# A four-layer attention and FFN kernel: another order of one stage's transfer queue, and a power in five pieces

## What was changed

The transfer queue of the stage is written in another order: the query weights of group 1 are asked for at the start of the stage and those of group g + 2 inside group g; the weights of the following FFN and of layer 3 are asked for inside group 0, behind the query weights of group 2. The power over the keys' variances (64 columns) is taken in five pieces: group 0; groups 1 and 2; 3 and 4; 5 and 6; 7.

```diff
--- before.py
+++ after.py
@@ -1341,11 +1341,8 @@
     with nc.Block() as block:
         @block.sync
         def _(e):
-            e.dma_start(m.wkv3[:, :, :], d.l3_wkv.rearrange("(c p) n -> p c n", p=P)).then_inc(m.l3_par, 16)
-            e.dma_start(m.b3[:, 0:2], d.l3_bq).then_inc(m.l3_par, 16)
-            e.dma_start(m.b3[:, 2:4], d.l3_bk).then_inc(m.l3_par, 16)
-            e.dma_start(m.bv[:, :], d.l3_bv.partition_broadcast(P)).then_inc(m.l3_par, 16)
-            e.dma_start(m.bp[:, :], d.l3_bp.partition_broadcast(P)).then_inc(m.l3_par, 16)
+            weights.load_q(e, 1)
+            weights.load_qx(e, 1)
             for k in range(6, NC):
                 kvx.store(e, k)
             kvx.wait_stored(e, NC)
@@ -1354,26 +1351,41 @@
                 kvx.store(e, k)
             kvx.wait_stored(e, 2 * NC)
             kvx.load_values(e, 0)
-            for i, (src, c) in enumerate(((d.l2f_gate, DC), (d.l2f_up, DC), (d.l2f_down, L2_I // P))):
-                e.dma_start(m.wf3[:, i, :].rearrange("p (c n) -> p c n", c=c),
-                            src.rearrange("(c p) n -> p c n", p=P)).then_inc(m.l2f_w, 16)
-            e.dma_start(m.had[:, :], d.hadamard).then_inc(m.l2f_w, 16)
-            with e.Fori(0, G - 1) as g:
-                n0 = U0 + UNITS * g
-                e.wait_ge(m.l2_qs, g + 1)
-                weights.load_q(e, g + 1)
-                e.wait_ge(m.l2_fill, FILLS * g + V0 + 1)
-                weights.load_kv(e, g + 1)
-                e.wait_ge(m.l2_qxs, g + 1)
-                weights.load_qx(e, g + 1)
+            e.wait_ge(m.l2_fill, V0 + 1)
+            weights.load_kv(e, 1)
+
+            def group(g, queries, first=False):
                 e.wait_ge(m.l2_normed, len(NORMED) * g + len(NORMED))
                 kvx.load_keys(e, g + 1)
                 e.wait_ge(m.l2_wos0, g + 1)
                 weights.load_out(e, g + 1, 0)
+                if queries:
+                    e.wait_ge(m.l2_qs, g + 2)
+                    weights.load_q(e, g + 2)
+                    e.wait_ge(m.l2_qxs, g + 2)
+                    weights.load_qx(e, g + 2)
+                if first:
+                    for i, (src, c) in enumerate(((d.l2f_gate, DC), (d.l2f_up, DC), (d.l2f_down, L2_I // P))):
+                        e.dma_start(m.wf3[:, i, :].rearrange("p (c n) -> p c n", c=c),
+                                    src.rearrange("(c p) n -> p c n", p=P)).then_inc(m.l2f_w, 16)
+                    e.dma_start(m.had[:, :], d.hadamard).then_inc(m.l2f_w, 16)
+                    e.dma_start(m.wkv3[:, :, :], d.l3_wkv.rearrange("(c p) n -> p c n", p=P)).then_inc(m.l3_par, 16)
+                    e.dma_start(m.b3[:, 0:2], d.l3_bq).then_inc(m.l3_par, 16)
+                    e.dma_start(m.b3[:, 2:4], d.l3_bk).then_inc(m.l3_par, 16)
+                    e.dma_start(m.bv[:, :], d.l3_bv.partition_broadcast(P)).then_inc(m.l3_par, 16)
+                    e.dma_start(m.bp[:, :], d.l3_bp.partition_broadcast(P)).then_inc(m.l3_par, 16)
                 e.wait_ge(m.l2_wos1, g + 1)
                 weights.load_out(e, g + 1, 1)
-                e.wait_ge(m.o, n0 + UNITS)
+                e.wait_ge(m.o, U0 + UNITS * g + UNITS)
                 kvx.load_values(e, g + 1)
+                if queries:
+                    e.wait_ge(m.l2_fill, FILLS * (g + 1) + V0 + 1)
+                    weights.load_kv(e, g + 2)
+
+            group(0, True, True)
+            with e.Fori(1, G - 2) as g:
+                group(g, True)
+            group(G - 2, False)
 
         @block.tensor
         def _(e):
@@ -1914,6 +1926,8 @@
                 if last:
                     round_weight(1)
                 else:
+                    if first:
+                        e.wait_ge(m.l2_rstd, measured(1, K0))
                     e.wait_ge(m.l2_normed, len(NORMED) * g + len(NORMED))
                     keys_factors(g + 1)
                     stats(g + 1, QX0)
@@ -1958,20 +1972,21 @@
                 ch(e.tensor_tensor(m.hrs[:, j, :], m.hve[:, j, :], m.mhalf[:, 0:4], ALU.pow))
                 e.tensor_tensor(m.hnb[:, j, :], m.hrs[:, j, :], m.hmean[:, j, :], ALU.mult).then_inc(m.l2_rstd, 1)
 
-            def keys_factors():
+            def keys_factors(gs):
+
+                n = len(gs)
                 e.wait_ge(m.l2_var, KEYS_MEASURED)
-                rstd = m.kfa[:, :, 0, :].rearrange("p g k -> p k g")
-                ch(e.tensor_tensor(rstd, m.ksum[:, 6], m.mhalf[:, 0:L2_GROUPS].unsqueeze(1).to_broadcast([P, NC, L2_GROUPS]),
-                                   ALU.pow))
-                e.tensor_tensor(m.kfa[:, :, 1, :].rearrange("p g k -> p k g"), rstd, m.ksum[:, 4], ALU.mult)\
-                    .then_inc(m.l2_rstd, 1)
+                rstd, nb = (m.kfa[:, gs[0]:gs[-1] + 1, i, :].rearrange("p g k -> p k g") for i in range(2))
+                ch(e.tensor_tensor(rstd, m.ksum[:, 6, :, gs[0]:gs[-1] + 1],
+                                   m.mhalf[:, 0:n].unsqueeze(1).to_broadcast([P, NC, n]), ALU.pow))
+                return e.tensor_tensor(nb, rstd, m.ksum[:, 4, :, gs[0]:gs[-1] + 1], ALU.mult)
 
             def group(g, last, first=False):
                 n0 = U0 + UNITS * g
                 factors(g, QX0)
                 if first:
                     factors(g, QX1)
-                    keys_factors()
+                    keys_factors([0]).then_inc(m.l2_rstd, 1)
                 if not last:
                     e.wait_ge(m.l2_fill, FILLS * g + Q1 + 1)
                     weights.split_query(e, ch, g + 1, Q)
@@ -1983,8 +1998,14 @@
                 if not first:
                     e.wait_ge(m.projected, ONE + n0 - 4)
                     weights.split_out(e, ch, g, 0)
+                if first:
+                    ch(keys_factors([1, 2]))
+                    ch(keys_factors([3, 4]))
                 if not last:
                     factors(g + 1, Q0)
+                    if first:
+                        ch(keys_factors([5, 6]))
+                        ch(keys_factors([7]))
                     factors(g + 1, Q1)
                     factors(g + 1, K0)
                 e.wait_ge(m.projected, ONE + n0)
```

## The computation

```python
def qx(h, w, w_scale, in_scale):             # _fp8_linear_pertensor
    return einsum('bsi,oi->bso', div_clamp_fp8(h, in_scale) * in_scale, w) * w_scale
h = ln(x)
for g in range(8):                           # D = 128 per head
    q, k, v   = heads of qx(h, wq), qx(h, wk), qx(h, wv)     # self attention, 256 keys
    q2        = heads of qx(h, wqx)                          # cross attention
    k2, v2    = heads of context @ w_kv_x.T                  # 512 keys
    q, k, q2, k2 = ln over the 128 of a head (mean, variance, rsqrt(variance + 1e-5))
    out_self  = softmax(q @ k.T / sqrt(128)) @ v
    out_cross = softmax(q2 @ k2.T / sqrt(128)) @ v2
y = fp8_linear(concat of all out_self and out_cross, wproj)
```

## Where the time went without the edit

| | |
|---|---|
| median time | 1071.1 us |
| profiled execution | 1074.49 us, span 1072.4 us, mean granted clock 0.96 |
| TensorE (PE) busy | 940.3 us, 88% |
| VectorE (DVE) busy | 716.4 us, 67% |
| ScalarE (ACT) busy | 581.8 us, 54% |
| GpSimd (POOL) busy | 309.7 us, 29% |
| transfers | 61.32 MB, mean 57 GB/s |

### Its profile

How to read it: one execution, slowest core, us unless ns; L and a number is a source line. 1 busy time by engine, 2 the same in 40 slices (tenths; PEclk the granted TensorE clock), 3 DMA queues, 4 the chain that set the end, 5 groups by cost and what they waited for, 6 DMA issues and landing times. The chain is left out here.

```text
span 1072.4 us, 17784 instructions
## 1 busy us (share of the span) xinstructions
PE 940.3 (88%) x5782; PEld 738.5 (69%) x5798; DVE 716.4 (67%) x1909; ACT 581.8 (54%) x1328; POOL 309.7 (29%) x323
## 2 busy tenths in 40 slices
PE   8899999989998989497979797979797788999888
PEld 5789898977994546266767575758585556545587
DVE  4777777775437568275858585858588887686453
ACT  2556565642223236455857575757676545387233
POOL 3423232145624003425142424242431000000461
PEclk9999999999999999788989898989899999999999
DMA  6100000002304332601110211120200060430120
GB/s 200 40 31 20 30 21 2 1 1 82 95 27 133 109 128 99 225 13 60 30 59 29 59 38 50 39 66 22 78 28 3 7 114 13 113 79 2 51 68 20
DMA packets 59223, 61.32 MB, mean 57 GB/s; under 512 B 6276, under 2 KB 52100, under 8 KB 58756
## 3 DMA queue, kind: packets, MB, share of 16 engines
q1 hardware_dynamic: 59160, 60.50, 18.9%
HBM read 46.69 MB, written 12.22 MB: 55 GB/s over the span
## 5 line engine op out<-in xcount | busy, mean ns | idle before, releaser
L1834 DVE TENSOR_REDUCE sb_nmax<-ps 128x2 f32<-128x512 f32 (+1 forms) x64 | 61.2, 956 | 75.0 <-PE ps L1429 74.9
L1958 POOL TENSOR_TENSOR sb_late_hrs<-sb_late_hve,sb_mhalf 128x4 f32<-128x4 f32 x40 | 41.0, 1024 | 207.1 <-DVE sb_late_hve L1810 207.1
L1650 ACT ACTIVATE sb_prob<-ps,sb_bias 128x512 f32<-128x512 f32 (+1 forms) x128 | 73.2, 579 | 41.6 <-DVE sb_bias L1835 41.1
L1622 ACT ACTIVATE sb_late_qxn<-ps,sb_late_hnb,sb_late_hrs 128x128 f32<-128x128 f32 x160 | 60.3, 463 | 52.6 <-POOL sb_late_hnb L1959 52.6
L1417 PE MATMUL ps<-sb_ident,sb_late_qxn 128*128 128x128 f32 x224 | 37.8, 295 | 56.9 <-ACT sb_late_qxn L1622 56.6
L190 DVE TENSOR_SCALAR sb_prob<-sb_prob,sb_rinv 128x512 f32<-128x512 f32 (+1 forms) x192 | 84.0, 479 | 3.4
L1417 PEld LDWEIGHTS ps<-sb_ident,sb_late_qxn 128*128 128x128 f32 x224 | 27.5, 151 | 75.6 <-ACT sb_late_qxn L1622 71.4
L99 POOL TENSOR_TENSOR sb_rstd<-sb_veps,sb_mhalf 128x4 f32<-128x4 f32 x9 | 9.1, 1009 | 210.0 <-DVE sb_veps L90 210.0
L1429 PE MATMUL ps<-sb_late_kT,sb_late_qxT 128*128 128x512 f32 x128 | 63.9, 623 | 6.4 <-ACT sb_prob L1650 5.5
L459 ACT ACTIVATE sb_l_probTa<-ps 128x512 fp32r<-128x512 f32 x64 | 34.7, 595 | 62.4 <-PE ps L201 62.4
L224 PE MATMUL ps<-sb_late_probT,sb_late_v 128*128 128x256 f32 x256 | 60.8, 380 | 0.7 <-ACT sb_late_outb L1667 0.7
(11 more groups left out here) (427 smaller groups left out, 2857.5 us busy)
## 6 DMA issues: line engine op xcount, KB each, us to landing
sb_wo<-in_l_wproj SPq DMA_DIRECT2D x16, 256.0 KB, 3.9
sb_late_kxr<-l_kvx_scratch SPq DMA_DIRECT2D x8, 512.0 KB, 3.8
sb_late_v<-l_kvx_scratch SPq DMA_DIRECT2D x8, 512.0 KB, 4.2
l_kvx_scratch<-sb_late_kT SPq DMA_DIRECT2D x7, 512.0 KB, 2.6
sb_l0e_gu<-in_l_gu SPq DMA_DIRECT2D x10, 352.0 KB, 3.6
sb_l_kst<-l_k_scratch SPq DMA_DIRECT2D x8, 400.0 KB
l_kvx_scratch<-sb_late_v SPq DMA_DIRECT2D x6, 512.0 KB, 2.8
sb_l3e_gu<-in_l_gu SPq DMA_DIRECT2D x9, 256.0 KB, 3.0
```

What stands on the lines that cost most here:

```text
L1622: last = e.activation(m.rows[:, j % 2, i * P:(i + 1) * P], src, ACT.Identity, scale=rs, bias=nb)
L1650: last = e.activation(m.prob[:, s % 2, t, 0:w], src, ACT.Exp, bias=m.bias[:, s % 2, t:t + 1], scale=SCORE_SCALE, accum_out=m.rsum[:, s % 2 ...
L1834: ch(e.tensor_reduce(m.nmax[:, s % 2, :], src, AX_X, ALU.max, negate=True))
```

## Timing with the edit

Change in run time: -4.8%.

The changed kernel takes 1019.5 us (median of 4 runs, 1017.61 to 1022.32) against 1070.51 us before (4 runs): 0.9517 of the time, 95% interval 0.9475 to 0.9559. That is 51.0 us less.

What follows compares the result with a forecast made beforehand. TensorE was taken to set the pace in steady groups, but for one stall in each. 6.9 us times 6 (41) plus 12 for the first group gave 53 us off 1071.1, hence 1018 us, between 1009 and 1030.

Steps and rivals of the forecast that it cites:

- 41 for the six middle groups: Steady groups of the fp8 attention: query weights resident a group earlier save 6.9 us times 6, 41 us.
- 12 for the first group: First group: power in pieces and query weights no longer behind 3 MB of others, worth 11 to 12 us.
- GpSimd's six waits for query weights: Steady groups: GpSimd waits 7.2 us on average, six times; ScalarE then TensorE wait too, TensorE 7.66 us in one group.
- possible extra outside the sum: Granted clock of this stage, 0.7 to 0.9 on the page: a part may come back too; no size given.
- the shift of the chain: Steady groups: with weights resident and splits run earlier, ScalarE could begin about 7.2 us earlier.
- The discount for VectorE: Steady groups: split falls where VectorE is busy, so 7.2 us is cut to 6.9 us per group.
- The five smaller powers: First group, GpSimd: by interpolation about 1.7 us for 8 columns and 2.9 us for 16, against 10.60 us whole.
- the first fill of queries: First group, TensorE: the fill that began at 457.26 us should begin near 446.
- the first pause: First group, TensorE: of 9.13 us idle during the 64-column power, about 3.6 us stays.
- The way to a slower end: Splits beside VectorE's busiest stretch and the reordered queue delay statistics and values beyond the stall: about 1080 us; slower 0.02.

## Afterwards

### Why the prediction was right

The prediction was 1018 us (1009 to 1030); the measured time is 1019.5 us. Its gain of 53 us was the sum of 41 for the six middle groups of this attention and 12 for the first group; in the traces they gave 41.6 and 11.1. GpSimd prepares the query weights of the next group in "splits": it scales each weight and writes it as two parts. TensorE then makes the next group's queries from them, a step called a fill.

**The main cause: GpSimd takes its operations in the order of its program, and a small one that ScalarE and TensorE needed stood behind a split that waited for a transfer.** The prediction said that GpSimd's six waits for query weights, 43.4 us in all, reach TensorE through ScalarE, which needs GpSimd's normalising factors. In the trace of the changed kernel none of them is left, and the six middle groups take 270.2 instead of 311.8 us, 41.6 less. With all else as changed but the query weights of the later groups asked for at the end of a group again, they took 311.0 us and the kernel 1057.55 us: the early weights carry this part alone. With the old queue and only the small operation (the factors of the second half of the cross queries, 1.01 us for their power) put in front of the split, the groups took 276.9 us and the kernel 1037.8 us. So TensorE did not need the weights at that time; the order of GpSimd's operations made it wait for them.

**The size of that part was right, its make-up was not.** The prediction took 6.9 us per group, all of it as idle time: a 7.2 us shift less 0.3 us for the split beside VectorE. In the traces TensorE's idle time fell by 31.1 us, 5.2 per group. The six pauses in front of the turned cross queries shrank from 45.2 to 9.5 us in all, 5.9 per group (from 7.66 to 1.58 us in one), and six new ones of about 1 us, 5.7 us in all, came up where TensorE waits for ScalarE's probabilities. The rest, 10.6 us or 1.8 per group, is matmuls that run faster: the granted clock of the middle groups was 0.92 and is 1.00. The prediction named the clock only as a possible extra outside the sum. So the term that was mis-sized is the shift of the chain (5.2 instead of 6.9 us of idle time per group), and the clock, which the sum left out, filled the gap. That 41 and 41.6 us agree so closely is in part luck.

**The clock follows the pauses.** In the kernel before, one pause lasted from 546.66 to 554.32 us. The granted clock was 0.50 (1.2 GHz) in the last 3.3 us of it and in the first 2 us behind it, where four transposes took 1.11 us, and back at 1.00 (2.4 GHz) 4 us behind it. Over the first 10 us behind the pause it was 0.84 on average, a mix of the two levels. After the change it was 1.00 in the same place and the transposes took 0.66 us. The Trainium skill ("TensorE: Matmul & The Clock Gate", "What's actually happening") says that the clock is lowered after idleness and restored by activity; this trace agrees, with 0.50 at the end of the pause and 1.00 again while TensorE was busy behind it, and with 0.92 against 1.00 over the middle groups.

```profile
546.00:554.30 8.30, 0.66 (x4) 0.23 (x2) 1.02 (x4) 1.54 (x5) 6.01 (x7) 0.78 0.31 92
554.30:564.30 10.00, 9.81 (x50) 8.19 (x51) 6.17 (x22) 8.69 (x27) 4.08 (x4) 0.84 0.00 0
551.00:554.30 3.30, 0.00 (x0) 0.00 (x0) 0.00 (x0) 1.54 (x5) 3.14 (x5) 0.50 0.00 0
554.30:556.30 2.00, 1.99 (x7) 1.81 (x8) 0.00 (x0) 2.00 (x5) 1.92 (x3) 0.50 0.00 0
558.30:560.30 2.00, 2.00 (x15) 1.78 (x14) 1.48 (x7) 1.63 (x6) 0.23 (x1) 1.00 0.00 0
```

These are windows of the kernel before: the pause of a middle group, the 10 us behind it, then the end of the pause and two parts of those 10 us. The columns are length, busy us (and instructions) of TensorE, its weight loads, VectorE, ScalarE and GpSimd, granted clock, share of the transfer engines, GB/s. The same 10 us after the change, from the copy at the start of the group:

```profile
572.20:582.20 10.00, 8.79 (x51) 7.18 (x52) 9.29 (x29) 9.54 (x29) 4.53 (x4) 1.00 0.01 2
```

**The discount for VectorE was too small.** The prediction expected the split to disturb VectorE now that it falls into its busiest stretch, and took 0.3 us per group for it; what kept the pauses from shrinking by the full 7.2 us was 1.3 us per group (5.9 instead of 7.2), and the new pauses came on top. In one middle group after the change a copy of 4 columns took 1.00 instead of 0.16 us, a two-input operation 1.56 instead of 0.69 us, and an operation of 4 columns in the statistics that the pause ends on took 1.15 instead of 0.17 us; GpSimd then waited 0.63 us for those statistics. That is a part of the 1.58 us of pause that remain. The two rows are all such two-input operations of the middle groups, before and after:

```profile
L1270 DVE TENSOR_TENSOR sb_l_outTr<-sb_late_pf,sb_late_pb 128x512 fp32r<-128x512 f32 x25 | 18.3, 731 | 0.9
```

```profile
L1270 DVE TENSOR_TENSOR sb_l_outTr<-sb_late_pf,sb_late_pb 128x512 fp32r<-128x512 f32 x25 | 27.9, 1114 | 0.9
```

With the splits elsewhere (the old queue, the small operation first) the same operation took 730 ns again, and the normalising of 256 columns 792 instead of the 350 ns of the kernel before. So the cost goes where the splits go. How much of the 1.3 us is due to it, no run shows.

**The first group: 12 us forecast, 11.1 measured.** In the kernel before, one power over 64 columns held GpSimd for 10.60 us, and the query weights stood in the queue behind 3 MB of other weights; TensorE paused 9.13 and 6.07 us for the two. The five smaller powers were put at about 1.7 us for 8 and 2.9 us for 16 columns and took 1.64 and 2.05, and 2.91 to 2.96; the first fill of queries was put near 446 us and began at 443.62 us (the stage began 1.5 us earlier), and 3.62 us of the first pause stayed, as said. The parts do not add up from single trials, though. With the new queue and the power in one piece the first group took 66.2 us, 5.8 more than after the whole change. With the pieces and the old queue it took 77.4 us, 6.0 more than before, and the kernel was 0.5% slower (1077.19 us): the wait at the fill grew from 6.07 to 12.21 us, and two of the remaining pieces, behind the late splits, held up the next factors, for which TensorE paused another 3.67 us. So the pieces gain only together with the new queue, where GpSimd ran them before the next variances came (it still waited 1.77 us for VectorE behind two of them).

**The way to a slower end** that the prediction named, VectorE's statistics and the values delayed by more than the stall was long, was real in kind and small in size: VectorE's busy time in the middle groups grew by 23.3 us (212.70 to 236.03), nearly 4 per group, and TensorE's idle time still fell by 31.1 us.

### What to carry to other kernels

Where an in-order engine waits for a transfer, look at what stands behind that wait in its program and who waits for it: moving one 1 us operation ahead gained 3.1% here, and an earlier transfer 4.8% with the rest of the change. Cutting a long operation into pieces pays only if the pieces fall into idle time; behind a wait that has not been mended they made the kernel 0.5% slower. When a stall of TensorE is removed, count the slow matmuls behind it too: here they were a quarter of the gain of the middle groups (10.6 of 41.6 us).

### What the runs showed of the hardware

- VectorE and GpSimd hold each other up. Beside GpSimd's 512-column operations a VectorE copy of 4 columns took 1.00 us instead of 0.16, and GpSimd's own copy into the high part 1.37 instead of 1.04 us. VectorE's maximum over 512 columns, read from PSUM, was not lengthened (690 ns before, 684 after). The Trainium skill ("GPSIMD Engine Reference", "1. Specifications") says that GpSimd's interfaces to SBUF are shared with VectorE, with contention for VectorE instructions in a 2-port mode or with two SBUF inputs. The two-input operation (128x512, from 731 to 1114 ns on average over the middle groups) and the one from PSUM agree with this. Whether the copy of 4 columns ran in such a mode, no row shows.
- A power on GpSimd grows by about 0.16 us for each column of 128 partitions: 1.01 us for 4 columns, 1.64 for 8 (2.05 in one case), 2.91 for 16 and 10.60 for 64. Cut into five pieces (two of 8, three of 16), the 64 columns took 12.5 us in all, about 0.5 us for each piece more, and each piece has a small multiplication of its own behind it (0.2 to 0.6 us).
